# A mixer stage on one core: the angle product moved ahead of the output product, and three smaller moves

**Profile.** One profiled execution on the slowest core, in us unless ns is written; L12 is line 12 of the kernel. 1 busy time (PEld: TensorE's weight loads), 2 busy tenths in 40 slices (PEclk: granted clock), 3 DMA queues, 4 the chain that ended last, 5 costly groups with the idle time before them and its releaser, 6 DMA issues. The chain is left out here.

```text
span 605.9 us, 17804 instructions
## 1 busy us (share of the span) xinstructions
PE 549.2 (91%) x6344; PEld 454.6 (75%) x6344; DVE 444.6 (73%) x1080; ACT 278.6 (46%) x548; POOL 229.1 (38%) x273
## 2 busy tenths in 40 slices
PE   5769999999999769999999899888999999999994
PEld 5647877777788547878777787666888888888883
DVE  3857877877788486788787777654787877877963
ACT  2266646746575316556456455543323333233220
POOL 2235435624643665144443435722022131131122
PEclk9979999999999858999999999997999999999998
DMA  7124222412432762654644545007066165175160
GB/s 223 35 92 123 84 88 72 120 53 86 104 109 65 201 189 75 181 144 127 168 131 124 146 129 178 9 5 174 23 156 133 61 157 128 52 171 117 46 156 18
DMA packets 55217, 67.42 MB, mean 111 GB/s; under 512 B 6705, under 2 KB 33104, under 8 KB 55152
## 3 DMA queue, kind: packets, MB, share of 16 engines
q1 hardware_dynamic: 52976, 63.58, 38.7%
q0 software_dynamic: 704, 1.92, 1.2%
q10 hardware_dynamic: 1472, 1.05, 0.7%
HBM read 49.26 MB, written 11.21 MB: 100 GB/s over the span
## 5 line engine op out<-in xcount | busy, mean ns | idle before, releaser
L1244 ACT ACTIVATE prob<-bank 128x512 f32<-128x512 f32 x128 | 69.4, 594 | 43.8 <-PE bank L1490 34.8
L1340 DVE TENSOR_REDUCE nmax<-bank 128x4 f32<-128x512 f32 x112 | 72.0, 684 | 23.3 <-PE bank L1490 22.0
L2022 PE MATMUL bank<-xT_hl_c,w_up 128*128 128x512 f32 x288 | 86.2, 423 | 2.9 <-ACTq L67 2.9
L1939 ACT ACTIVATE sg<-bank 128x512 f32<-128x512 f32 x72 | 43.0, 598 | 94.8 <-PE bank L2022 92.3
L2033 PEld LDWEIGHTS bank<-w_down,hid 128*128 128x128 f32 x576 | 73.9, 191 | 11.3 <-DVE hid L1979 4.8
L2033 PE MATMUL bank<-w_down,hid 128*128 128x128 f32 x576 | 76.4, 276 | 2.8 <-DVE hid L1979 1.8
L1480 PE MATMUL bank<-neg_i,mask 64*128 64x256 bf16 x512 | 52.6, 285 | 14.1 <-DMA q_stack<-q_scratch 4.1
L2022 PEld LDWEIGHTS bank<-xT_hl_c,w_up 128*128 128x128 f32 x288 | 50.2, 194 | 10.0 <-issue 3.1
L1979 DVE TENSOR_TENSOR hid<-gu,share 128x512 f32<-128x512 f32 x64 | 47.7, 746 | 5.3 <-DMA share<-cw_scratch 3.3
L1975 DVE TENSOR_TENSOR gu<-sg,bank_pair 128x512 f32<-128x512 f32 x48 | 32.8, 683 | 22.4 <-ACT sg L1939 15.7
L1738 POOL TENSOR_TENSOR xT_hl_c<-rest,xT_hl_c 128x512 fp32r<-128x512 f32 x7 | 9.0, 1285 | 95.5 <-ACT xT_hl_c L1719 95.5
(11 more groups left out here) (216 smaller groups left out, 1175.6 us busy)
## 6 DMA issues: line engine op xcount, KB each, us to landing
share<-cw_scratch SPq DMA_DIRECT2D x64, 256.0 KB, 5.6
rows<-sum_rows_scratch SPq DMA_DIRECT2D x32, 256.0 KB, 3.4
k_stack<-k_scratch SPq DMA_DIRECT2D x32, 128.0 KB, 2.7
q_stack<-q_scratch SPq DMA_DIRECT2D x32, 128.0 KB, 2.9
prev<-xnext SPq DMA_DIRECT2D x16, 224.0 KB, 2.5
k_scratch<-k_part SPq DMA_DIRECT2D x16, 192.0 KB, 2.4
q_scratch<-q_part SPq DMA_DIRECT2D x16, 192.0 KB, 2.5
x<-xT_in SPq DMA_DIRECT2D x8, 256.0 KB, 8.2
```

The costliest lines, as they stand in the source:

```text
L1244: act.activation(prob[:, b % 2, ORDER[n], :, :], (TT0, TT1)[n % 2][:, :], ACT.Exp, scale=XD ** -0.5)\
L1340: dve.tensor_reduce(nmax[:, b, 4 * u:4 * u + 4], (SS0, SS1)[n % 2][:, :].rearrange("p (i k) -> p i k", i=4), AX_X, ALU.max, negate=True).t ...
L1939: act.activation(sg[:, k, :], GG[k][:, :], ACT.Silu).then_inc(a_s.sem, 1)
L2022: mm = pe.matmul(bank[:, :], w_up[:, which, a, c, :], xT_hl[par][:, v, :], start=(n == 0), stop=(n == 2))
```

**Timings so far.**

| | before |
|---|---|
| median of 3 runs | 606.78 us (605.13 to 608.89) |
| profiled execution, its own time | 607.67 us |
| span of the profiled execution | 605.9 us |
| mean granted TensorE clock | 0.965 |
| busy TensorE / VectorE | 549.2 us (91%) / 444.6 us (73%) |
| busy ScalarE / GpSimd | 278.6 us (46%) / 229.1 us (38%) |

**Reference program.**

```python
proj = u @ w_in.T
z, x, B, C, dd_dt, dd_A, trap, angles = jnp.split(proj, idx, axis=-1)
A = jnp.minimum(-jax.nn.softplus(dd_A), -A_FLOOR)
dt = jax.nn.softplus(dd_dt + dt_bias)
tr = jax.nn.sigmoid(trap)
theta = jnp.cumsum(jnp.tanh(angles)[:, :, None, :] * dt[..., None] * jnp.pi, axis=1)
def step(carry, inp):
    sr, si, px = carry
    dt_t, A_t, tr_t, th, bt, ct, xt = inp
    alpha = jnp.exp(A_t * dt_t)[:, :, None, None]
    beta = ((1.0 - tr_t) * dt_t)[:, :, None, None] * alpha
    gamma = (tr_t * dt_t)[:, :, None, None]
    base = bt[:, None, None, :] * (px[..., None] * beta + xt[..., None] * gamma)
    rc = jnp.cos(th)[:, :, None, :]
    rs = jnp.sin(th)[:, :, None, :]
    sr = sr * alpha + jnp.concatenate([base[..., :R] * rc, base[..., R:]], axis=-1)
    si = si * alpha + base[..., :R] * rs
    y = jnp.sum((sr[..., :R] * rc + si * rs) * ctb[..., :R], axis=-1) + jnp.sum(sr[..., R:] * ctb[..., R:], axis=-1)
    return ((sr, si, xt), y)
y = jnp.moveaxis(ys, 0, 1) + D[None, None, :, None] * x_h
out = y * jax.nn.silu(z_h)
return out.reshape(b, l, D_INNER) @ w_out.T
x = _layernorm(x + mixer(x))
```

**Change tried.** The moves, all in the mixer:

- theta of group g + 2 is issued in group g ahead of the output product of g; it was issued in group g + 1 ahead of the skip product. Theta of group 1 is issued before the loop.
- ScalarE computes a one-column sine before it waits for the fractions.
- VectorE scales the inputs in two calls; the own half of the second pair of sequences comes behind the rotation, ahead of the mix product of the third sequence.
- GpSimd makes the steps of group g + 2 behind the causal fills of group g + 1; it made them at the head of the group.
- For the first pair the two halves stay together.

```diff
         def sines(act, g):
+            act.activation(sine_table[:, :], phase[:, 0:1], ACT.Sin)
             for k in range(2):
                 act.wait_ge(s_frac.sem, s_frac.at(g, k))
...
             def group(g, par, left):
-                if left == 2:
-                    steps_of(pool, g + 2)
...
                 if left:
                     for b in range(1, GS):
                         causal(pool, g + 1, b)
+                    if left == 2:
+                        steps_of(pool, g + 2)
...
-            def inputs_of(g, q):
+            def scaled(g, q, s, dst):
+                dve.tensor_tensor(dst.rearrange("p b (h e) -> p (b h) e", h=HEADS),
+                                  (PX0, PX1)[q][:, :].rearrange("p (b h e) -> p (b h) e", b=2, h=HEADS),
+                                  bc(shares[:, s, bass.ds(g * GS + 2 * q, 2), :].rearrange("p b h -> p (b h)")[:, :, None],
+                                     [P, 2 * HEADS, HD]), ALU.mult).then_inc(s_xg.sem, 1)
+
+            def later_of(g, q):
                 dve.wait_ge(s_xx.sem, s_xx.at(g, q))
                 dve.wait_ge(s_prev[1 - q].sem, s_prev[1 - q].at(g - 1 + q))
...
+                scaled(g, q, 1, xnext[:, :, :])
+
+            def own_of(g, q):
+                dve.wait_ge(s_y.sem, s_y.at(g - 1, 2 * q + 1))
+                scaled(g, q, 0, w_tok[:, 2 * q:2 * q + 2, :])
...
                     if b == 1:
-                        inputs_of(g, 1)
+                        later_of(g, 1)
+                    if b == 2:
+                        own_of(g, 1)
...
                 if left:
                     gates(g + 1)
-                    inputs_of(g + 1, 0)
+                    later_of(g + 1, 0)
+                    own_of(g + 1, 0)
...
             def group(g, par, left):
-                if left:
-                    theta(pe, g + 1)
                 skip(g, par)
...
                 if left:
                     first_scores(g + 1, 1 - par)
+                    if left == 2:
+                        theta(pe, g + 2)
                     mixer_output(pe, t, g, PX1)
...
             first_scores(0, 0)
+            theta(pe, 1)
             pairs(pe, group)
```

More of the change, by code:

```diff
@@ L315, in mixer @@
         upto = sb("upto", [P, P])
-        phase = sb("phase", [P, 1])
+        phase, sine_table = sb("phase", [P, 1]), sb("sine_table", [P, 1])
         soft = sb("soft", [P, NSEQ, 2 * HEADS])
@@ L948, in _ @@
             dve.wait_ge(s_later, 16)
-            inputs_of(0, 0)
+            later_of(0, 0)
+            own_of(0, 0)
             pairs(dve, group)
```

**Predicted.** It took TensorE to bound the mixer, hardly waiting, so only its real waits could be gained. Per group +1.8 +0.1 -0.8 to -0.3, likeliest +1.45 us, times 6 = +8.7; 606.8 + 8.7 = 615.5 us, range 610 to 620.5.

**After the run.** Run time went up by 1.4%.

| | before | after |
|---|---|---|
| median (4 runs each) | 606.71 us (605.13 to 608.89) | 615.04 us (614.04 to 617.10) |
| ratio, 95% interval | | 1.0136 (1.0101 to 1.0171) |
| profiled execution, own time and span | 607.67, 605.9 us | 614.04, 612.3 us |
| last output product of the mixer starts | 203.49 us | 213.16 us |

The change makes the kernel 8.3 us slower. From the page after: the busy times and the granted clock in 40 slices.

A forecast was written before the change was run, and what follows sets the result against it.

The forecast's parts named there:

- The gain of the other moves: Mixer, TensorE's waits: earlier sine table, own half behind the rotation and later steps save 0.8 to 0.3 us a group.
- 5.4 us of waits: TensorE between 50 and 185 us: 3.1 us for mix product, 1.3 for own half plus previous rows, 1.0 for rotation.
- The early angles bring nothing: Mixer, VectorE: the fractions follow the mix product, so having the angles earlier gains nothing.
- The term of the pause: Mixer, groups 0 to 5: with theta ahead of the output product, TensorE stands still about 1.8 us a group.
- the slack of one group: Mixer: 0.17 us between the mix product's end at 110.85 us and the second scores' start at 111.02 us.
- VectorE's path: Mixer, from output product to second scores: said to take 3.73 us, which TensorE fills with theta, skip and tokens.
- Theta's own wait for the gate product: Mixer, TensorE: theta, moved ahead of the output product, must also wait about 0.1 us for the gate product.
- The sum: Mixer, per group: +1.8 +0.1 -0.8 to -0.3, likeliest +1.45 us, times 6 groups = +8.7 us.

**Why the prediction was right, and where its terms were not.**

The forecast was 615.5 us (range 610 to 620.5), slower by over 1% at 0.75; measured were 615.04 us against 606.71 us.

**The main cause is the place of theta.** VectorE runs its list in order, and there the first mix product of the next group stands behind the residual sum, which needs the output product. With theta (about 1.95 us of TensorE) ahead of the output product, the sum and the mix product come that much later, while TensorE has that much less to do before the second scores want the mix product. TensorE then stands still at the second scores for 1.3 to 1.8 us in each of six groups; its waits for the mix product grew from 3.1 to 10.3 us in about 140 us of the mixer. With theta alone put back behind the output product the changed kernel took 601.92 us, 13.1 us less; with theta ahead as the only change the kernel took 617.53 us. With theta ahead but the mix product moved ahead of the sum on VectorE it took 604.82 us and the pause was gone: the harm was the order on VectorE behind a later producer, not theta itself nor the later sum.

**The gain of the other moves: close, in part by luck.** The forecast named 5.4 us of waits of TensorE (for the mix product, the own half and the rotation) as all that could be gained, and took 0.3 to 0.8 us of it a group. The sine table, the own half and the steps, without theta, made the kernel 5.3 us faster (601.92 against 607.19 us), which looks like all of it. But of the 5.4 us of waits only 2.5 us went, and the mixer's last output product came 3.9 us earlier (199.62 against 203.49 us). What this trace gained beyond that lies behind the mixer (398.3 against 402.4 us), which no move touches. With theta ahead, the same three moves brought 2.5 us (615.04 against 617.53 us), or 0.4 us for each of the six groups. Which of the three gave how much was not measured.

**The early angles bring nothing: right, by the traces.** With theta made earlier, ScalarE has the angles of the next group earlier. But the fractions, which need them, follow the mix product on VectorE. Before, the angles of one group are ready at 109.80 us, and the fractions start at 110.77 us, behind the mix product. After, the angles are ready at 110.66 us and the fractions start at 115.21 us, again behind the mix product.

**The term of the pause was mis-sized.** The forecast took the slack of one group, 0.17 us from the end of the mix product to the second scores, and from it a pause of 1.8 us more in each of six. The wait at the second scores grew by 1.5 us in three groups, from nothing to 1.51, 1.54 and 1.55 us; by 1.0 us in two, from about 0.77 to 1.81 and 1.78 us; and by 1.31 us in the last. That is 8.0 us in all, not 10.8. In the two groups the operation just ahead of the mix product on VectorE (its low half), now late, no longer met GpSimd's addition and took 0.69 instead of 1.44 us, which gave part of the delay back. (The forecast also called the 3.73 us from the end of the output product to the second scores VectorE's path. They are TensorE's stretch; VectorE's was 3.56 us, and the difference is the slack.) The net growth of a period without the part of the clock was 1.0 us in three groups (from 20.76 to 21.79 us in one of them), 0.8 us in two and 1.7 us in the last, where the old waits had been only 0.2 us and nothing was gained back. Together it was 6.3 us, where the sum had 1.45 us each, 8.7 us. Theta's own wait for the gate product, 0.1 us a group in the sum, was 0.19 us in two groups; one of 0.69 us for the steps of GpSimd, once, had no term.

**The sum lacked a term for the clock.** Behind two of the six pauses the granted clock fell from 2.4 to 1.2 GHz, for about 3.4 and 6.8 us, and TensorE took 1.0 and 2.5 us longer for the same matmuls, 3.5 us in all. That was so in the profiled execution; the mean granted clock was 0.956 to 0.964 in the four executions of the changed kernel and 0.964 to 0.974 in the 19 of the kernel before. The missing clock term and the mis-sized pause nearly cancel: 6.3 + 3.5 = 9.8 us by the mixer's periods, against 8.7 us forecast. So the total came out closer than its parts, by luck.

**The stretch behind the mixer had no term either.** In the profiled executions the mixer's last output product came 9.7 us later, but the span grew by only 6.4 us. From there to the end it took 402.4 us before and 399.1 us after, though no move touches this part. Most of the difference goes with the clock: there TensorE ran at half the clock for about 35 us before and 27 us after (summed over slices of 1 us), and was busy 366.9 and 363.9 us with the same matmuls. In the four experiments this stretch took between 398.3 and 402.0 us, and it does not follow what was done to the mixer. Why the clock is low for longer in some of these executions is open. The medians, 8.3 us apart, lie between 6.4 and 9.7 us.

**What to carry to other kernels.**

Before work is moved ahead of a producer, ask what stands *behind* its consumer in that consumer's program order: the moved item delays the whole list, and the first item of it that the moving engine itself waits for sets the price. If the consumer's list can be reordered so that this item goes first, most of the price is gone (604.82 against 615.04 us). Measure the slack in more than one group: in two of six groups of this loop the scores waited 0.77 us already, where in the others they did not wait. And look at the granted clock row after any change that adds pauses to TensorE.

**What the runs showed of the hardware.**

- A pause of TensorE of only 1.5 to 1.8 us can be followed by 3.4 or 6.8 us at half the granted clock, but need not be. It happened behind two of six pauses with all moves (those of 1.81 and 1.78 us) and behind one of six with theta moved alone (1.50 us; behind 1.81 and 1.78 us it did not), so the length of the pause alone did not decide. Behind pauses of 2.4 to 2.6 us, made by idle work on VectorE, it happened five times in six, once already during the pause, at about 164.9 us.
- VectorE slows down while GpSimd adds: a 128x512 product of two SBUF operands took 1.78 us instead of 0.66 us, the low half 1.44 instead of 0.69 us, and GpSimd's addition 1.61 instead of 1.28 us. The Trainium skill ("SBUF — State Buffer", SBUF: two separate sides) says that the two engines share a pair of ports, which one instruction holds until its end while the other waits, also where a VectorE instruction with two SBUF inputs meets a GpSimd instruction that reads SBUF. The measured durations agree roughly: the product of 1.78 us started at 114.96 us, the addition ended at 116.19 us, and 0.66 us more would be 116.85 us, where 116.74 us was measured. It makes padding with idle VectorE work a poor ruler: three products of about 0.66 us took 3.1 us.
